# The keys, values and weight sums of a quantized cross-attention, made in the stage of the attention before it

### What is the reference?

```python
x = _layernorm(x + _L2_attn_ref(x, w_qkv, b_qkv, w_out, b_out))            # single head, 4 x 256 tokens of 256
x = _layernorm(x + _L2_xattn_ref(x, ctx_2048, Wq, bq, Wkv, bkv, Wp, bp))   # 1024 queries, 1024 keys, 16 heads of 16
x = _layernorm(x + _L2_ffn_ref(...))                                       # experts with ternary weights

def _L2_xattn_ref(x, cond, Wq, bq, Wkv, bkv, Wp, bp):
    q = (x @ Wq + bq).reshape(1, B * N, H, hd)
    kv = (cond @ Wkv + bkv).reshape(1, -1, 2, H, hd)
    k, v = kv[:, :, 0], kv[:, :, 1]
    ...                                    # q * scale; heads moved ahead of tokens
    q = _fq_sym(q, axis=-1)                # s = max|x| / 127; round(x / s) * s
    k = _fq_sym(k, axis=-1)
    v = _fq_sym(v, axis=2)
    attn = softmax(einsum('bhqd,bhkd->bhqk', q, k))
    attn = _fq_unsigned(attn, axis=-1)
    out = einsum('bhqk,bhkd->bhqd', attn, v)
    ...
    return out @ Wp + bp
```

### What was edited?

Products, turns, roundings and terms of the keys, the values and eleven weight sums move from `quantized_inputs` into `L2_attn`, as items put between its own; the two buffers of its output projection hold the items, so that projection starts after the last of them. The weights from the sixth expert matrix on are fetched a layer earlier. The second half of the attention's normalisation moves into `quantized_inputs`, and the core begins when the first pair of queries has landed, with a wait for the other three ahead of unit 32.

```diff
+SPLIT = 16
+EARLY = 5
...
+def fetch_weights(g, i, n=None):
+    n0 = g.spans[i][0]
+    n = g.spans[i][1] if n is None else n
+    g.nc.sync.dma_start(g.wbuf[i][:, 0:n], g.weights[:, n0:n0 + n]).then_inc(g.weights_in, 16)
...
+            keys.start(ctx, sems[6:21], [py[0][:, :], py[1][:, :]])
+            fin = Finish(g, ctx, sems[21:], py, sc, before=g.Y)
...
+                project(0)
+                carry.turn(0)
+                carry.turn(1)
+                project(1)
+                scores(0)
+                pe.wait_ge(carry.stored, 2)
+                pe.wait_ge(g.weights_in, keys.arrived)
+                keys.item(0)
+                keys.item(1)
+                project(2)
+                keys.item(2)
+                keys.item(3)
+                turns(0)
+                scores(1)
+                keys.item(4)
+                outputs(0)
+                keys.item(5)
+                project(3)
+                keys.item(6)
+                turns(1)
+                keys.item(7)
+                scores(2)
+                keys.item(8)
+                outputs(1)
+                keys.item(9)
+                turns(2)
+                keys.item(10)
+                scores(3)
+                keys.item(11)
+                pe.wait_ge(keys.stored, 8)
+                project_out(0)
+                outputs(2)
+                project_out(1)
+                turns(3)
+                outputs(3)
+                project_out(2)
+                project_out(3)
                 fin.turn(0)
-                fin.turn(1)
...
+                carry.root()
+                take(0)
+                carry.store(0)
+                carry.store(1)
+                take(1)
+                exponentials(0)
+                keys.store(0)
+                keys.store(1)
+                take(2)
+                exponentials(1)
+                keys.first_term(0)
+                keys.store(4)
+                store(0)
+                keys.store(5)
+                keys.first_term(1)
+                keys.second_term(0)
+                take(3)
+                exponentials(2)
+                keys.second_term(1)
+                keys.store(8)
+                keys.first_term(2)
+                store(1)
+                keys.store(9)
+                keys.first_term(3)
+                keys.second_term(2)
+                keys.store(10)
+                exponentials(3)
+                keys.store(11)
+                keys.second_term(3)
+                keys.sum_weights(EARLY, EARLY + 1)
+                store(2)
+                keys.sum_weights(EARLY + 1, EARLY + 6)
+                store(3)
+                keys.sum_weights(EARLY + 6, SPLIT)
+                fin.root(0)
+                fin.store(0)
+            @block.gpsimd
+            def _(pool):
+                keys.clear_spare()
+                keys.scale(0)
+                for p in range(1, keys.PAIRS):
+                    keys.scale(p)
+                    keys.third_term(p - 1)
+                keys.third_term(keys.PAIRS - 1)
             @block.sync
             def _(sp):
+                keys.turn_out()
...
+                take(0)
+                dve.wait_ge(carry.x, 4)
+                add_bias(1)
+                take(1)
+                maxima(0)
+                normalise(0)
+                dve.wait_ge(before, 2)
+                take(2)
+                keys.round(0)
+                copy_turned(0)
+                keys.round(1)
+                maxima(1)
+                normalise(1)
+                keys.remainder(0)
+                take(3)
+                keys.remainder(1)
+                keys.round(2)
+                copy_turned(1)
+                maxima(2)
+                normalise(2)
+                keys.round(3)
+                keys.remainder(2)
+                copy_turned(2)
+                keys.remainder(3)
+                maxima(3)
+                normalise(3)
+                keys.largest_value(0)
+                finish(0)
+                keys.largest_value(1)
+                keys.scale_values()
+                copy_turned(3)
+                keys.round_values(0)
+                finish(1)
+                fin.variance(0)
+                keys.round_values(1)
                 fin.normalise(0)
-                finish(B - 1)
-                fin.variance(1)
-                fin.normalise(1)
+                finish(2)
+                finish(3)
...
+        quantized_inputs(g, W, qT, sq, wp, keys, g.ahead)
+        quantized_core(g, qT, keys.kT, keys.vi, sq, wp, g.ahead, weights)
...
+                if u == 32:
+                    nc.tensor.wait_ge(g.queries_in, 16 * (NT - 2))
...
+class KeysAhead:
...
+    PAIRS = NT // 2
+    RING = ([("k", 0, 0), ("k", 1, 0), ("t", 0, 0), ("t", 1, 0), ("k", 0, 1), ("k", 1, 1), ("t", 2, 0), ("t", 3, 0)]
+            + [("v", m, n) for m in range(2) for n in range(2)])
+    def __init__(self, g, W, ctx, arrived):
+        self.g, self.W, self.arrived = g, W, arrived
+        sb, _ = places(g, ctx)
+        self.kT = sb("kT", [P, NT, 8, P], BF16)
+        self.vi = sb("vi", [P, 2, NT, P], F16)
+        self.sv = sb("ka_sv", [P, 2])
+        self.early_in = g.early_in
+    def terms(self, ctx):
+        sb, _ = places(self.g, ctx)
+        self.ks = [sb(f"ka_s{i}", [P, 32, 4, 16], BF16) for i in range(self.PAIRS)]
+    def start(self, ctx, sems, ps):
...
+        self.vb = self.g.wd[:].rearrange("p e k n -> p (e k n)")[:, 0:2 * TOK].bitcast(F16).rearrange("p (m n) -> p m n", m=2)
...
+    def count(self, n, kinds):
+        return sum(item[0] in kinds for item in self.RING[:n])
+    def wait_free(self, e, r):
+        if r >= 2:
+            if self.RING[r - 2][0] == "t":
+                e.wait_ge(self.rounded, self.count(r - 1, "t"))
+            else:
+                e.wait_ge(self.stored, self.count(r - 1, "kv"))
+    def item(self, r):
+        nc, g = self.g.nc, self.g
+        kind, m, n = self.RING[r]
+        ps = self.ps[r % 2]
+        self.wait_free(nc.tensor, r)
+        if kind == "t":
+            nc.tensor.wait_ge(self.stored, 2 * (m // 2) + 2)
+            for t in range(2):
+                for k in range(2):
+                    at = (2 * (m % 2) + t) * P
+                    last = nc.tensor.transpose(ps[:, t * S + k * P:t * S + k * P + P], self.kc[:, k, at:at + P], g.ident)
+            last.then_inc(self.turned, 1)
+            return
+        w = self.W("wkv", 2)[:, :, 0:256] if kind == "k" else self.W("wkv", 2)[:, :, 256:512]
+        for k in range(2):
+            last = nc.tensor.matmul(ps, w[:, k, m * P:m * P + P], g.CT[:, k, n * 512:n * 512 + 512], start=(k == 0),
+                                    stop=(k == 1))
+        last.then_inc(self.product, 1)
+    def store(self, r):
+        nc = self.g.nc
+        kind, m, n = self.RING[r]
+        nc.scalar.wait_ge(self.product, self.count(r + 1, "kv"))
+        if kind == "k":
+            if n == 1:
+                nc.scalar.wait_ge(self.turned, 2)
+            nc.scalar.activation(self.kc[:, m, :], self.ps[r % 2], ACT.Identity,
+                                 bias=self.W("bk")[:, m:m + 1]).then_inc(self.stored, 1)
+        else:
+            nc.scalar.activation(self.v[:, m, n * 512:n * 512 + 512], self.ps[r % 2], ACT.Identity,
+                                 bias=self.W("bv")[:, m:m + 1]).then_inc(self.stored, 1)
+    def first_term(self, p):
+        nc = self.g.nc
+        nc.scalar.wait_ge(self.kscaled, p + 1)
+        if p == 0:
+            nc.scalar.wait_ge(self.zeroed, self.PAIRS)
+        nc.scalar.copy(self.ks[p][:, :, 0, :], self.kf[p % 2][:]).then_inc(self.first, 1)
+    def second_term(self, p):
+        nc = self.g.nc
+        nc.scalar.wait_ge(self.rest, p + 1)
+        nc.scalar.copy(self.ks[p][:, :, 1, :], self.kf[p % 2][:]).then_inc(self.second, 1)
+    def sum_weights(self, first, last):
+        nc, ahead = self.g.nc, self.g.ahead
+        for i in range(first, last):
+            if i == EARLY:
+                nc.scalar.wait_ge(self.early_in, 16)
+            else:
+                nc.scalar.wait_ge(self.summed, i - EARLY)
+            nc.scalar.activation(ahead.low[0][:], ahead.items[i][0], ACT.Abs,
+                                 accum_out=ahead.part[:, i:i + 1]).then_inc(self.summed, 1)
+    def clear_spare(self):
+        for x in self.ks:
+            self.g.nc.gpsimd.memset(x[:, :, 3, :], 0.0).then_inc(self.zeroed, 1)
+    def scale(self, p):
+        nc = self.g.nc
+        nc.gpsimd.wait_ge(self.rounded, p + 1)
+        if p >= 2:
+            nc.gpsimd.wait_ge(self.made, p - 1)
+        nc.gpsimd.tensor_tensor(self.kf[p % 2][:], self.xq[p % 2][:],
+                                bcast(self.sk[:, 2 * p:2 * p + 2, :].rearrange("p t h -> p (t h)"), 16),
+                                ALU.mult).then_inc(self.kscaled, 1)
+    def third_term(self, p):
+        nc = self.g.nc
+        nc.gpsimd.wait_ge(self.second, p + 1)
```

(201 more changed lines are left out.)

117 lines of the change are left out of this document (4 added, 113 removed).

### Where does the old version spend its time?

One profiled execution on the slowest core, in us unless ns is written; L12 is line 12 of the kernel. 1 busy time (PEld: TensorE's weight loads), 2 busy tenths in 40 slices (PEclk: granted clock), 3 DMA queues, 4 the chain that ended last, 5 costly groups with the idle time before them and its releaser, 6 DMA issues. The chain is left out here.

```text
span 1792.3 us, 26822 instructions
## 1 busy us (share of the span) xinstructions
PE 1505.7 (84%) x9125; PEld 920.0 (51%) x9125; DVE 1291.4 (72%) x2624; ACT 1076.8 (60%) x2417; POOL 568.3 (32%) x511
## 2 busy tenths in 40 slices
PE   7957999999999899889979879874999888546945
PEld 3643566666677663566763356751223335234623
DVE  3666766667566545799878559538999867675788
ACT  2125756666565425899848668426999833616835
POOL 0205423133130000799735030014991000233540
PEclk9979999999999999999999889997555579867969
DMA  5000000000000010111036340027999910011000
GB/s 231 27 5 30 1 1 1 1 1 1 1 1 1 1 63 29 37 48 59 24 71 102 63 94 2 27 104 155 180 186 186 181 33 1 7 53 42 2 1 25
DMA packets 213688, 93.07 MB, mean 52 GB/s; under 512 B 205969, under 2 KB 206993, under 8 KB 211889
## 3 DMA queue, kind: packets, MB, share of 16 engines
q1 hardware_dynamic: 213408, 90.97, 22.6%
q10 hardware_dynamic: 144, 0.40, 0.1%
HBM read 39.36 MB, written 1.11 MB: 23 GB/s over the span
## 5 line engine op out<-in xcount | busy, mean ns | idle before, releaser
L1100 POOL TENSOR_TENSOR ss_u<-dx,b_rows 128x512 f32<-128x512 f32 x128 | 158.0, 1304 | 195.8 <-POOLq L195 193.9
L798 ACT ACTIVATE gq_p<-gq_s,gq_bias,gq_rq 128x512 f32<-128x512 f32 x128 | 98.4, 773 | 110.8 <-DVE gq_bias L865 110.7
L2237 ACT ACTIVATE qc_p<-qc_s,qc_bias,sq 128x1024 int16<-128x1024 f32 x128 | 154.0, 1203 | 17.3 <-DVE qc_bias L2203 6.6
L2201 DVE TENSOR_REDUCE qc_mx<-qc_s 128x1 f32<-128x1024 f32 x128 | 155.4, 1214 | 3.1 <-PE qc_s L2136 3.1
L1197 DVE TENSOR_TENSOR_SCAN ss_h<-ss_decay,ss_u 128x512 f32<-128x512 f32 x128 | 154.4, 1220 | 4.2 <-ACT ss_decay L1110 1.9
L719 POOL TENSOR_TENSOR gq_xw<-gq_x,weights 128x512 f32<-128x512 f32 x48 | 54.9, 1144 | 321.2 <-ACT gq_x L746 319.8
L2136 PE MATMUL qc_s<-kT,qT 64*128 64x512 bf16 x256 | 130.8, 617 | 12.4 <-ACT qc_p L2237 7.3
L654 PE MATMUL gq_s<-gq_KT,gq_QT 128*128 128x512 f32 x256 | 122.2, 600 | 2.4 <-ACT gq_p L798 2.4
L676 PE MATMUL gq_o<-gq_pT,gq_V 128*128 128x256 f32 x512 | 121.2, 380 | 1.4 <-DVE gq_pT L901 1.4
L862 DVE TENSOR_REDUCE gq_mx<-gq_s 128x1 f32<-128x512 f32 x128 | 88.1, 691 | 43.6 <-PE gq_s L654 42.8
L901 DVE COPY gq_pT<-gq_t 128x512 f32<-128x512 f32 x64 | 44.2, 691 | 95.9 <-PE gq_t L664 95.7
(11 more groups left out here) (634 smaller groups left out, 3780.4 us busy)
## 6 DMA issues: line engine op xcount, KB each, us to landing
b_rows<-b_rows SPq DMA_DIRECT2D x16, 512.0 KB, 3.6
weights<-in_weights SPq DMA_DIRECT2D x1, 6152.0 KB, 18.1
weights<-in_weights SPq DMA_DIRECT2D x1, 5248.0 KB, 17.1
weights<-in_weights SPq DMA_DIRECT2D x1, 3072.0 KB, 9.9
weights<-in_weights SPq DMA_DIRECT2D x2, 1155.0 KB, 6.4
weights<-in_weights SPq DMA_DIRECT2D x1, 2156.0 KB, 8.2
qc_pT<-qc_p SPq DMA_TRANSPOSE x128, 3.3
weights<-in_weights SPq DMA_DIRECT2D x1, 1410.0 KB, 9.0
```

The source lines that it names most:

```text
L798: nc.scalar.activation(pr[c % 2][:, t, :], sc[t][:, :], ACT.Exp, bias=bias[:, c, t:t + 1], scale=rq[b % 2][:, t, u:u + 1], accum_out=sm[:, ...
L1100: nc.gpsimd.tensor_tensor(u_in[i % 3][:, :], dx[:, m, hf * HT:hf * HT + HT], rows.rows[c % 2][:, n % rows.NEACH, :], ALU.mult).then_inc(in ...
L2201: nc.vector.tensor_reduce(mx[:, i:i + 1], sc[i % 3][:, :], AX.X, ALU.max, negate=True).then_inc(maxed, 1)
L2237: nc.scalar.activation(pi[i % R][:, :], sc[i % 3][:, :], ACT.Exp, bias=bias[:, i:i + 1], scale=sq[:, t, h:h + 1], accum_out=sm[:, i:i + 1] ...
```

### How fast was the old version?

| what | value |
|---|---|
| three runs before, us | 1797.41, 1792.17, 1797.12 (median 1797.12) |
| the profiled execution's own time, us | 1794.15 |
| its span, us | 1792.3 |
| busy share of the span: TensorE, VectorE, ScalarE, GpSimd | 84%, 72%, 60%, 32% |
| TensorE weight loads (overlap its matmuls) | 51% |

### What happened to the run time?

About level: a run takes 0.25% less time than it did.

| kernel | median of 20 runs, us | lowest to highest, us | ratio, 95% interval |
|---|---|---|---|
| before | 1795.03 | 1792.17 to 1801.14 | 1 |
| changed | 1791.22 | 1785.15 to 1794.32 | 0.9975 (0.9967 to 0.9984) |

What follows compares the result with a forecast made beforehand. Each stage was taken to end with its slowest engine: TensorE in the attention, a VectorE chain in the inputs. 25 us less in the inputs, 19 more in the attention: some 6 us gained, 1791 us, range 1781 to 1799.

Steps and rivals of the forecast that it cites:

- The inputs 25 us shorter: Inputs' stage, bound by VectorE's chain: without four roundings, the values' work and most weight sums, about 49 us becomes 24.
- the first two products were expected colder: Start of the inputs' stage: the two products left there, reckoned at 3.60 us, would run colder.
- The attention 19 us longer: Attention's stage: eight products and four turns add about 16 us on TensorE; with waits, less some 5 us, 19 longer.
- whatever is put in front of a matmul delays all that follows: Attention's stage, 1160 to 1170 us: TensorE is busy without a gap, so little of the added 16 us finds one.
- The root behind the sums: Attention's stage: five weight sums stand ahead of the root on which the last residuals depend; no size given.
- The second half out of the attention, some 5 us: End of the attention's stage: its last normalisation and turn move out, taking some 5 us off.
- The core unchanged, its queries early: Core after the inputs: paced as before, with queries landing long before their wait; no change in time.

### Why was the prediction right in its time, and where its steps failed?

The forecast was 1791 us, 1781 to 1799; the measured median is 1791.22 us. The likeliest class was "faster by over 0.3%", with 0.52; measured were 0.25%, which falls in the class given 0.36. That the figure fits to 0.2 us is luck: 6 us were taken from a median of three runs, 1797.1 us, while twenty runs put the kernel before at 1795.0 us and the gain at 3.8 us. The three terms were 25 us off the inputs, 19 us on the attention and nothing in the core; the profiles show 25.4 us, 21.0 us and 0.6 us.

- **The main cause.** The net gain is worth the second half of the attention's normalisation, which the change lets the next stage do beside its first products. That part alone, on the kernel before, brought 105.0 us for the two stages, from 109.5 us, and the whole change 105.1 us; the ratio of that part alone was 0.9982, that of the change 0.9975. With everything of the change but that part the kernel took 1.0019 of the time before: the large move, keys, values and weight sums, took 22.8 us out of the inputs and put 25.0 us into the attention. 5.6 us of these come from one place, a square root queued behind weight sums: the whole change with the root moved ahead of the last five took 99.5 us for the two stages and 0.9952 of the time before. So the large move, with that mended, earns some 5.5 us beside the second half alone, and as built it gave them away.
- **The parts don't simply add.** The second half was worth 4.5 us alone and 6.6 us inside the change. With it put back into the changed kernel's attention, that stage was 4.0 us longer and the inputs 2.6 us longer. The first two products there took 6.25 us, at a granted clock of 0.59, in place of 3.67 us at 1.00, and a tiny operation of VectorE took 2.04 us beside a GpSimd addition.
- **The inputs 25 us shorter: right.** It was read that VectorE's chain bounds that stage and that four roundings, the values' work and the wait for keys leave it. The stage went from 48.2 to 22.8 us, VectorE's busy time in it from 34.9 to 18.9 us. One term was wrong: the first two products were expected colder, and took 3.67 us, at the same granted clock, 1.00, as the 3.60 us they were reckoned from.
- **The attention 19 us longer: 21.0 us.** The step that failed is that whatever is put in front of a matmul delays all that follows, as TensorE was busy without a gap. That was read from 10 us of the stage; the gap-free stretch ends at 1173 us in the kernel before, 25 us ahead of the stage's end. With half of the moved products left out TensorE's busy time in the stage fell by 6.5 us and the stage by 3.3 us, as TensorE's idle time rose by 3.2 us, in waits for ScalarE and VectorE. So added TensorE time and the other engines' waits overlap in part, and the forecast's sum, 16 us of TensorE's time and a share for waits that was given no figure, less 5 us, was not made of parts that add. That it missed by 2 us only is in part luck. TensorE's first wait in the stage of the kernel before:

```profile
1171.39 1.89 PE L1921 MATMUL si_o<-si_pT,si_v 128*128 128x256 f32 x8
1174.93 1.97 PE L3745 MATMUL si_y<-weights,si_oT 128*128 128x256 f32 x8 [1.65 <-DVE Y L3752]
```

- **The root behind the sums: right, and larger than the forecast could show.** It was named as a wait with no figure. With the root put ahead of the last five sums, nothing else changed, the stage was 5.6 us shorter and the kernel took 0.9952 of the time before. About 3.5 us are the wait and 2.3 us the stretch from the last projection to the stage's end: behind 6.34 us without work TensorE's granted clock was 0.61 in its mean, between its levels of 1.2 GHz (0.5) and 2.4 GHz (1.00), and 1.00 in the same stretch with the root ahead. The Trainium skill's page "ScalarE: Activation LUTs", section "Table sets: the hidden batching unit", states that cheap functions, abs among them, are in every set. The trace agrees: the five sums of absolute values behind the root needed no further table load.
- **The second half out of the attention, some 5 us: 4.7 us alone, 4.0 us inside the change.** It was counted as one small term of the attention, without asking what it costs where it lands. In the inputs of the kernel before it costs a net 0.16 us: VectorE was waiting there, and the first four products took 7.1 us in place of 8.6. So the net gain of the change as built could be had without the large move, and the prediction did not see that.
- **The core unchanged, its queries early: right.** The core took 205.1 us before and 205.6 after; with the same core it took 207.5 us in another run. Putting the wait for all queries back made the inputs 1.6 us longer, a real but small part of the gain.

What was left out: no run has the root ahead and the second half back at once, so how much the keys' move would gain by itself with its root mended is only read from the parts. The two stages took 111.7 us with the second half back, and TensorE's long wait was 6.33 us there as well; less the 5.6 us of the root that would be 106.1 us against 109.5, an estimate. No run puts the weights' earlier fetch back alone, so what it costs or gives is not shown.

### What carries over to other kernels?

When work is moved into an earlier stage, price each part where it lands: work that fills a wait of the engine that bounds the next stage is nearly free, while items woven into in-order lists cost TensorE's time first and then waits of the other engines. Ahead of a short operation on which the end of a stage depends, look for long optional work on the same engine; a square root behind five weight sums cost 5.6 us. A large move that nets little may carry a small one that earns as much as the whole, and be held back by the order of one engine's list. Running the small one alone shows the first (105.0 us for the two stages, against 105.1), and moving the late operation alone shows the second (99.5 us).

### What did the runs show of the hardware?

A tiny operation of VectorE took 2.01 us beside a long one of GpSimd, on the path to the root of the second half. The timeline of the changed kernel:

```profile
1220.50 2.00 POOL L4229 TENSOR_TENSOR X<-X,weights 128x1024 f32<-128x1024 f32 x1 [21.67 <-POOLq L198]
1220.52 2.01 DVE L3902 TENSOR_SCALAR mv<-mv 128x4 f32<-128x4 f32 x1
```

The same operation on 128x4 took 0.18 us with the second half alone on the kernel before, where GpSimd was clearing a buffer in that time and its addition came later. With the second half put back into the changed kernel's attention, another tiny operation of VectorE, on 128x32, took 2.04 us beside the same kind of addition. The Trainium skill's page "SBUF — State Buffer", section "SBUF: two separate sides", states that VectorE and GpSimd share one pair of ports under an exclusive lock: of a GpSimd instruction and a VectorE instruction of the kinds that use the pair, the one that starts first holds it for its whole length. The trace agrees: GpSimd starts 0.02 us ahead, and the two end within 0.03 us of each other. No run moves the addition alone, so the lock as the cause is argued and not shown.
